# Bilinear corners added by multiply-adds in PSUM, and layer normalisation in one pass over the tokens

## What was changed

`layernorm` makes one pass: TensorE multiplies by identity minus 1/128, which gives the centred values in PSUM (1024 columns at a time); ScalarE squares them; TensorE makes the variances on all 128 partitions; ScalarE makes exp(-0.5 ln(variance + eps)); VectorE multiplies. The rows, the two DMAs and the second pass go. Only the borders of the padded images are zeroed. In `deformable` the nine taps are taken in three thirds. For each tap ScalarE writes corner 0 times its weight to PSUM (9 instructions a chunk), and VectorE adds corners 1, 2 and 3 by one multiply-add each (27 instructions a chunk). Transposes and their copies go by thirds. ScalarE's part for the next image comes after the chunk's scaling. Half the stores of the first table are issued from ScalarE's queue.

```diff
+            dve.wait_ge(const, 16)
+            dve.tensor_scalar(K.centre[:, :], K.ident[:, :], -1.0 / P, None, ALU.add)
...
+    PAIRS = 2
+    TURNS = BLOCKS // (2 * PAIRS)
+
+    def columns(i, q, h):
+        return bass.ds(i * (PAIRS * POS) + q * POS + h * BLK, BLK)
+
...
-                with pe.Fori(0, BLOCKS // TURN) as i:
-                    for h in range(TURN):
-
-                        pe.matmul(mean[h][:, :], K.mean[:, :], K.x[:, columns(i, h)], start=True, stop=True).then_inc(mean_ready, 1)
-                    for h in range(TURN):
-                        pe.wait_ge(squared, i * TURN + h + 1)
-                        pe.matmul(var[h][0:1, :], K.mean[:, 0:1], sq[h][:, :], start=True, stop=True).then_inc(var_ready, 1)
-                pe.wait_ge(gathered, 16)
-                with pe.Fori(0, BLOCKS // TURN) as i:
-                    for h in range(TURN):
-                        pe.wait_ge(normed, i * TURN + h + 1)
-                        pe.nop()
-                        pe.matmul(scale[h][:, :], K.ones[0:1, :], row[:, columns(i, h)], start=True, stop=True).then_inc(spread, 1)
+                with pe.Fori(0, TURNS) as i:
+                    for q in range(PAIRS):
+                        pe.wait_ge(normed, i * PAIRS + q + 1)
+                        for h in range(2):
+                            last = pe.matmul(centre[q][:, h * BLK:(h + 1) * BLK], K.centre[:, :], K.x[:, columns(i, q, h)], start=True, stop=True)
+                        last.then_inc(centred, 1)
+                    for q in range(PAIRS):
+                        pe.wait_ge(squared, i * PAIRS + q + 1)
+                        for h in range(2):
+                            last = pe.matmul(var[q][:, h * BLK:(h + 1) * BLK], K.mean[:, :], sq[q][:, h * BLK:(h + 1) * BLK], start=True, stop=True)
+                        last.then_inc(var_ready, 1)
+                act.preload_act_table_set("natural_log_exp_and_others")
+                act.wait_ge(eps_set, 1)
+                with act.Fori(0, TURNS) as i:
+                    for q in range(PAIRS):
+                        act.wait_ge(centred, i * PAIRS + q + 1)
+                        act.activation(sq[q][:, :], centre[q][:, :], ACT.Square).then_inc(squared, 1)
+                    for q in range(PAIRS):
+                        act.wait_ge(var_ready, i * PAIRS + q + 1)
+                        act.activation(root[q][:, :], var[q][:, :], ACT.Ln, bias=epsilon[:, 0:1]).then_inc(logged, 1)
+                    for q in range(PAIRS):
+                        act.wait_ge(logged, i * PAIRS + q + 1)
+                        act.activation(root[q][:, :], root[q][:, :], ACT.Exp, scale=-0.5).then_inc(inverted, 1)
 
             @block.vector
             def _(dve):
-                dve.memset(deal[:, TILES:TILES + 1], eps).then_inc(zeroed, 1)
+                dve.sem_inc(normed, PAIRS)
+                dve.memset(epsilon[:, :], eps).then_inc(eps_set, 1)
                 if padded:
-                    dve.memset(K.pad[:, :], 0.0).then_inc(zeroed, 1)
-                    dve.wait_ge(zeroed, 2)
-                dve.sem_inc(normed, TURN)
-                with dve.Fori(0, BLOCKS // TURN) as i:
-                    for h in range(TURN):
-                        dve.wait_ge(mean_ready, i * TURN + h + 1)
-                        dve.tensor_tensor(view(i, h), grid(K.x[:, columns(i, h)]), grid(mean[h][:, :]), ALU.subtract).then_inc(centred, 1)
-                dve.wait_ge(rooted, 1)
-                dve.reciprocal(deal[:, 0:TILES], deal[:, 0:TILES]).then_inc(inverted, 1)
-                with dve.Fori(0, BLOCKS // TURN) as i:
-                    for h in range(TURN):
-                        dve.wait_ge(spread, i * TURN + h + 1)
-                        dve.tensor_tensor(view(i, h), view(i, h), grid(scale[h][:, :]), ALU.mult).then_inc(normed, 1)
+                    borders = K.pad[:, :].rearrange("p (b y x) -> p b y x", b=IMAGES, y=PADDED)
+                    for edge in (0, PADDED - 1):
+                        dve.memset(borders[:, :, edge, :], 0.0)
+                        dve.memset(borders[:, :, 1:PADDED - 1, edge], 0.0)
+                with dve.Fori(0, TURNS) as i:
+                    for q in range(PAIRS):
+                        dve.wait_ge(inverted, i * PAIRS + q + 1)
+                        dve.tensor_tensor(view(i, q), grid(centre[q][:, :]), grid(root[q][:, :]), ALU.mult).then_inc(normed, 1)
...
+        acc = [K.bank[g][:, 0:THIRDS * P].rearrange("p (t d) -> p t d", d=P) for g in range(THIRDS)]
+        z_bank = [K.bank[3 + j][:, 0:THIRDS * P].rearrange("p (t n) -> p t n", n=P) for j in range(2)]
+        out_bank, tok_bank, off_conv = K.bank[5][:, 0:GROUP * P], K.bank[6], K.bank[7][0:OFF_ROWS, :]
+        off_bank = K.bank[7][:, 0:CHUNKS * OFF_ROWS].rearrange("p (k r) -> p k r", r=OFF_ROWS)
+        grids = [table.rearrange("(y x) (c d) -> y x c d", x=ANCHORS, d=P) for table in tables]
+
+        def store(eng, b, k, c):
+            y0, x0 = 4 * k + 1 - c // 2, 1 - c % 2
+            eng.dma_start(grids[b][y0:y0 + 4, x0:x0 + SIDE, c, :], tok[:, k, :]).then_inc(table_in[b % 2], 16)
+
         with nc.Block() as block:
             @block.sync
             def _(sp):
-                for to, src in ((w_off, "L0_conv_w_off"), (w_conv, "L0_conv_w_conv")):
-                    sp.dma_start(to[:, :, :] if to is w_off else to[:, :], a[src]).then_inc(loaded, 16)
-                for to, src in ((neg_qy, "neg_qy"), (neg_qx, "neg_qx")):
+                sp.dma_start(w_off[:, :, :], a["L0_conv_w_off"]).then_inc(w_off_in, 16)
+                for to, src in ((neg_qy, "neg_qy"), (neg_qx, "neg_qx"), (w_conv, "L0_conv_w_conv")):
...
+        def store(eng, b, k, c):
+            y0, x0 = 4 * k + 1 - c // 2, 1 - c % 2
+            eng.dma_start(grids[b][y0:y0 + 4, x0:x0 + SIDE, c, :], tok[:, k, :]).then_inc(table_in[b % 2], 16)
...
-                            for c in range(CORNERS):
-                                y0, x0 = 4 * k + 1 - c // 2, 1 - c % 2
-                                sp.dma_start(grid[y0:y0 + 4, x0:x0 + SIDE, c, :], tok[:, k, :]).then_inc(table_in[b % 2], 16)
+                            for c in range(CORNERS if b else 2):
+                                store(sp, b, k, c)
...
                     if n >= SLOTS:
-                        pool.wait_ge(summed, n - SLOTS + 1)
+                        pool.wait_ge(summed, THIRDS * (n - SLOTS + 1))
...
+                pe.wait_ge(loaded, 64)
                 for n in range(N):
                     b, k = n // CHUNKS, n % CHUNKS
                     if k < HALF and b + 1 < IMAGES:
                         front(b + 1, k)
-                    pe.wait_ge(summed, n + 1)
-                    if n:
-                        pe.wait_ge(z_out, n)
-                    for t in range(TAPS):
-                        to = eight[:, t, :] if t < TAPS - 1 else ninth
-                        last = pe.transpose(to, sums[n % 2][:, t, :], K.ident[:, :])
-                    last.then_inc(turned, 1)
+                    for g in range(THIRDS):
+                        m = THIRDS * n + g
+                        pe.wait_ge(summed, m + 1)
+                        if m >= 2:
+                            pe.wait_ge(z_out, m - 1)
+                        for j in range(THIRDS):
+                            last = pe.transpose(z_bank[m % 2][:, j, :], sums[n % 2][:, THIRDS * g + j, :], K.ident[:, :])
+                        last.then_inc(turned, 1)
                     if n % GROUP == 0 and n:
                         contract(n // GROUP - 1)
                 contract(N // GROUP - 1)
...
-                def turned_out(n):
-                    h = n // GROUP
-                    act.wait_ge(turned, n + 1)
+                def first_corner(n, g):
+                    b, k, r = n // CHUNKS, n % CHUNKS, n % SLOTS
+                    if n:
+                        act.wait_ge(summed, THIRDS * (n - 1) + g + 1)
+                    for j in range(THIRDS):
+                        t = THIRDS * g + j
+                        last = act.mul(acc[g][:, j, :], rows[r][:, t, 0, :], weight[b % 2][:, k, t, 0:1])
+                    last.then_inc(scaled, 1)
+
+                def turned_out(n, g):
+                    m, h = THIRDS * n + g, n // GROUP
+                    act.wait_ge(turned, m + 1)
                     if h >= 2:
                         act.wait_ge(conved, h - 1)
                     at = slice((n % GROUP) * P, (n % GROUP + 1) * P)
-                    act.copy(zt[h % 2][:, 0:TAPS - 1, at], eight)
-                    act.copy(zt[h % 2][:, TAPS - 1, at], ninth).then_inc(z_out, 1)
+                    act.copy(zt[h % 2][:, THIRDS * g:THIRDS * (g + 1), at], z_bank[m % 2]).then_inc(z_out, 1)
 
                 for q in range(HALF):
                     tokens(0, q)
+                    act.wait_ge(tok_out, q + 1)
+                    for k in (2 * q, 2 * q + 1):
+                        for c in (2, 3):
+                            store(act, 0, k, c)
```

(102 more changed lines are left out.)

10 lines of the change are left out of this document (2 added, 8 removed).

## The program it belongs to

```python
def _ln_c(v, eps=1e-06):
    m = jnp.mean(v, axis=1, keepdims=True)
    s = jnp.var(v, axis=1, keepdims=True)
    return (v - m) / jnp.sqrt(s + eps)
...
        def _sample_group(img, py, px):
            ...
            y0 = jnp.floor(py)
            x0 = jnp.floor(px)
            wy = py - y0
            wx = px - x0
            ...
            out = gather(y0, x0) * ((1.0 - wy) * (1.0 - wx)) + gather(y0, x0 + 1.0) * ((1.0 - wy) * wx) + gather(y0 + 1.0, x0) * (wy * (1.0 - wx)) + gather(y0 + 1.0, x0 + 1.0) * (wy * wx)
            return jnp.transpose(out, (1, 0, 2, 3))
...
            out = jax.lax.conv_general_dilated(x, w_off, ...) + b_off[None, :, None, None]
            o1, o2, m = jnp.split(out, 3, axis=1)
            ...
            sampled = jax.vmap(jax.vmap(_sample_group))(xg, py, px)
            y = sampled * mask
            y = y.reshape(b, C * KK, H, W)
            return jnp.einsum('bkhw,ok->bohw', y, w_conv)
```

## Baseline

| | |
|---|---|
| time, median of 3 runs (lowest to highest) | 11921.92 us (11919.18 to 11922.45) |
| the profiled execution: its own time, span | 11917.36 us, 11915.2 us |
| busy over the span: PE, DVE, ACT, POOL | 7065.0, 6798.9, 3529.0, 5437.5 us |
| deformable convolution, from its first DMA to its last addition | 89.57 to 1227.11 us |
| there: first gather starts | 135.55 us |
| there: GpSimd's gathers start to start, where nothing holds them | 1.25 us |
| normalisation ahead of the state-space scan, from its table load | 5761.24 to 5829.26 us |
| there: TensorE's first pass for 4 x 512 columns, turn to turn | 7.15 us |
| there: last variance row copied to first spreading matmul | 5793.97 to 5800.76 us |
| granted TensorE clock, mean (1.00 is full speed) | 0.771 |

### Profiler output for the unedited kernel

The page is one execution under the profiler, slowest core; times in us unless marked ns, Lnnn a source line. Parts: engine busy times, 40 slices in busy tenths (PEclk is TensorE's granted clock), DMA queues, the critical chain, the costliest instruction groups (busy, mean ns, idle before and its releaser), DMA issues. The chain is left out here.

```text
span 11915.2 us, 75390 instructions
## 1 busy us (share of the span) xinstructions
PE 7065.0 (59%) x17502; PEld 3052.2 (26%) x17502; DVE 6798.9 (57%) x6952; ACT 3529.0 (30%) x6016; POOL 5437.5 (46%) x3419
## 2 busy tenths in 40 slices
PE   4443898311120000006888887878878887987998
PEld 2222333111110000002233333333333333333333
DVE  4667332588991201123388888888888786323443
ACT  2334231000000000002354554554554553312333
POOL 3445000000067677741188888888888884000000
PEclk7666899555555555558888989989898997988999
DMA  4545000600001122100033333233233331000000
GB/s 129 149 145 162 9 0 2 198 17 0 0 3 7 25 15 20 19 14 7 25 89 88 87 88 87 88 89 89 85 88 89 87 88 45 2 3 15 0 0 14
DMA packets 378845, 645.70 MB, mean 54 GB/s; under 512 B 83136, under 2 KB 152252, under 8 KB 377052
## 3 DMA queue, kind: packets, MB, share of 16 engines
q1 hardware_dynamic: 289084, 476.47, 13.5%
q0 software_dynamic: 89376, 165.16, 6.7%
HBM read 540.07 MB, written 100.81 MB: 54 GB/s over the span
## 5 line engine op out<-in xcount | busy, mean ns | idle before, releaser
L972 POOL TENSOR_TENSOR l2c_state<-l2c_dtx,l2c_b_all 128x1024 f32<-128x1024 f32 x1024 | 2386.9, 2354 | 547.4 <-PE banks L1039 449.1
L1039 PE MATMUL banks<-l2c_state,identity 128*128 128x512 f32 x4096 | 2173.5, 668 | 233.2 <-DVE l2c_state L1274 160.3
L1308 DVE TENSOR_TENSOR_SCAN l2c_state<-banks,l2c_state 128x512 f32<-128x512 f32 x1024 | 1220.5, 1215 | 444.7 <-ACT banks L1206 393.4
L1554 POOL DMA_INDIRECT gatg_rows<-gat_node_rows,gatg_idx x1152 | 1253.3, 1088 | 381.9 <-issue 381.9
L1206 ACT ACTIVATE banks<-l2c_dt,l2c_decay_rate 128x512 f32<-128x512 f32 x2048 | 1327.2, 684 | 239.1 <-DVE l2c_state L1308 234.5
L1308 DVE TENSOR_TENSOR_SCAN l2c_state<-banks,l2c_carry,l2c_state 128x512 f32<-128x512 f32 x1024 | 1253.5, 1270 | 62.4 <-ACT banks L1206 62.0
L1039 PEld LDWEIGHTS banks<-l2c_state,identity 128*128 128x128 f32 x4096 | 854.4, 214 | 1365.0 <-issue 1084.9
L1274 DVE TENSOR_TENSOR l2c_state<-l2c_state,banks 128x1024 f32<-128x1024 f32 x704 | 845.1, 1200 | 199.3 <-PE banks L1057 198.4
L1887 PE MATMUL banks<-identity,gat_runs 128*20 128x128 f32 x128 | 16.7, 300 | 1518.4 <-PEq L1756 1518.4
L981 POOL TENSOR_TENSOR l2c_state<-l2c_state,l2c_c_all 128x1024 f32<-128x1024 f32 x320 | 752.3, 2351 | 107.8 <-DVE l2c_carry L1265 107.8
L356 POOL DMA_INDIRECT l0c_rows<-l0c_table,l0c_idx x576 | 545.5, 947 | 554.1 <-DVE l0c_sums L538 327.7
(11 more groups left out here) (527 smaller groups left out, 10823.0 us busy)
## 6 DMA issues: line engine op xcount, KB each, us to landing
l2c_b_all<-l2c_rows SPq DMA_DIRECT2D x1024, 256.0 KB, 3.3
l2c_c_all<-l2c_rows SPq DMA_DIRECT2D x320, 256.0 KB, 4.4
gat_edge_rows<-gatg_rows SPq DMA_DIRECT2D x1, 49152.0 KB
gatg_rows<-gat_node_rows,gatg_idx POOLq DMA_INDIRECT x1152, 2.9
l0c_table<-l0c_tok SPq DMA_DIRECT2D x256, 64.0 KB
gat_edge_rows<-gate_out SPq DMA_DIRECT2D x9, 1536.0 KB, 5.6
l0c_rows<-l0c_table,l0c_idx POOLq DMA_INDIRECT x576, 3.6
gat_dst_at_start<-gatg_rows SPq DMA_DIRECT2D x1, 8192.0 KB
```

The costliest lines, as they stand in the source:

```text
L972: pool.tensor_tensor(st[k % RING][:, :, :], dtx[c][:, :, :], both(b_all[k % B_SLOTS]), ALU.mult).then_inc(fed, 1)
L1039: last = pe.matmul(y_bank[h][:, :], K.ident[:, :], st[k % RING][:, h, :], start=(d == 0 and k % D_STATE == 0), stop=(k % D_STATE == D_STAT ...
L1308: dve.tensor_tensor_scan(st[k % RING][:, h, :], decay[k % 2][:, h, :], st[k % RING][:, h, :], initial, ALU.mult, ALU.add).then_inc(scanned, 1)
L1554: pool.indirect_dma_start(out=self.rows[j][:, f, :, :].rearrange("p a b -> p (a b)"), out_offset=None, in_=self.node_rows, in_offset=bass. ...
```

## Expected

VectorE and the slots were taken to bound the deformable convolution before, GpSimd's gather issue after. Savings of 325 us there and some 90 us in eight normalisations, together 415 us, gave 11505 us, range 11410 to 11640.

## On the chip

Faster: a run takes 4.1% less time than it did.

The changed kernel takes 11428.82 us (11424.55 to 11433.23, 8 runs) against 11920.55 us (11914.09 to 11925.23, 8 runs) of the kernel before, run beside it: a ratio of 0.9588 (95% interval 0.9577 to 0.9598), 491.7 us less.

A forecast was written before the change was run, and what follows sets the result against it.

The forecast's parts named there:

- What bounds before: Deformable convolution before: VectorE and the slots bound it, 10.5 us of work a chunk, the reduction also waiting for ScalarE.
- The new bound: Deformable convolution after: GpSimd's issue of nine gathers, 11.25 us a chunk, 720 us for 64 chunks; stage 810 us.
- the allowance around it: Deformable convolution, beside the gathers: 40 us start, 25 us first arrival and tail, 25 us contention and stalls at image borders.
- The multiply-adds: Deformable convolution on VectorE: 27 multiply-adds, at most 8.3 us a chunk, from 0.308 us for a similar one.
- The second queue: Start of the deformable convolution: about 40 us, from 46 before, less by the second queue.
- The normalisations: Eight normalisations wholly on the path: about 68 us each before, 57 after, 11 saved each, some 90 over eight.
- The 5 us of start: One-pass normalisation: 5 us added to four turns of 13 us, making 57 us.
- The 13: One-pass normalisation: 13 us taken for each turn, between sums of 11.2 at full clock and 17 at half.
- The range's low side: Whole kernel, low end 11410 us: full clock in the normalisations and gathers without contention.
- The side on which it could have ended: Deformable convolution: multiply-adds of 0.8 us with waits, 22.4 us a chunk, stage 1430, kernel about 12130 us; slower 0.03.

## Looking back

### Why the prediction was right on the side and the range, and where its sum was off

It said 11505 us (11410 to 11640), faster with a chance of 0.95; 11428.82 us was measured. Of 415 us forecast, 492 came.

**The main cause.** In the deformable convolution before the change, VectorE needed 10.6 us for each of the 64 chunks of 128 positions (reduction 8.0, scaling 2.5), less than the 11.25 us in which GpSimd issues the nine gathers of a chunk. What made the stage slow were waits: in seven of the eight images VectorE's reductions stood still (52.0 us in one of them, 345.1 us in all) for ScalarE's scalings, which stood in program order behind copies that waited up to 23 us for TensorE's part for the next image, its offsets and its positions transposed for the table. The stage took 1137.5 us. The change moves those copies behind the scalings and cuts VectorE's work to 7.0 us a chunk; the stage takes 782 us, and the gathers, 9 x 1.25 us a chunk without a gap, set its pace. Either edit alone brings most of this. With only the two lines of the order moved in the kernel before, it went from 11915 to 11613 us, 302 us. With everything changed but the place of those copies (and with the PSUM banks shared out differently, which by itself took 11423 us, as much as the changed kernel), it took 11493 us; taking off the 138 us that the one-pass normalisation is worth, that is 284 us for the new arithmetic (the multiply-adds, the thirds, half of ScalarE's scalings and the second queue, which no run takes apart). Together they brought 352 us, not 586, because both take away the same waits: a reduction that starts late harms only where GpSimd waits for its slot (one of four buffers for gathered rows), and a faster VectorE makes up for the late start. With the new arithmetic under the old order VectorE still stood idle for 296.2 us ahead of its multiply-adds, but GpSimd waited only 65.9 us for the sums, against 327.7 in the kernel before and 0.6 in the changed one. With one gather of nine left out and all arithmetic kept, the changed kernel took another 76 us less, so the gathers are the floor that both edits come near.

The Trainium skill says, in PSUM — Partial Sum Buffer, section "Engine vs sequencer instructions", that the queues of ScalarE and VectorE are strictly first in, first out. The trace before agrees: the 18 scalings start at 570.43 us, behind the copy that had been waiting for TensorE for 17.8 us, although nothing in them needs it: VectorE had read the other half of the same rows at 559.22 us.

**What bounds before: the waits were named, but too much was put on the arithmetic.** The prediction said that VectorE and the slots bound the stage before, with 10.5 us of work a chunk and a wait behind the next image's offsets. It did not price the wait. The price stood in the trace: 14.1 + 19.9 + 6.4 + 11.6 = 52.0 us in one image, and 345.1 us of idle time ahead of the reductions in all. The 10.5 us are below the gathers' 11.25; with the waits mostly gone and the old arithmetic kept, the kernel was already 302 us faster.

**The new bound: right.** 64 x 11.25 = 720 us of gathers were forecast, and GpSimd's wait for sums fell from 327.7 to 0.6 us. The term that was mis-sized is the allowance around it: 40 us for the start, 25 for arrival and tail, 25 for contention and stalls. Measured: 44.2 us from the first DMA to the first gather, 720 us of gathers, some 18 us from the last gather to the end, and nothing for contention. 325 us were forecast for the stage, 356 came.

**The multiply-adds: right as a bound.** The forecast was at most 8.3 us a chunk, 27 times the 0.308 us that an operation of 144 columns took before. They ran at 7.0 us, 0.26 us from start to start, though each is recorded at 0.35 us, so neighbours overlap. The Trainium skill says of the reduction, in VectorE: DVE Perf Modes, section "Rules for kernel authors", that it is "the slowest DVE op" and that one should consider restructuring. Restructuring paid here, but not by a faster operation: the reduction took 8.0 us for 4608 columns, 1.7 ns a column, and the 27 multiply-adds 7.0 us for 3456, 2.0 ns a column. They win because reduction and scaling together covered 6912 columns, in 10.5 us. Even so the new arithmetic was worth 284 us by itself only since it made up for late starts; with the order moved first, it added 50.

**The second queue: less than was taken.** Half the stores of the first table go out from ScalarE's queue. The time from the first DMA to the first gather was forecast to go from 46 to 40 us with it; it went from 46.0 to 44.2.

**The normalisations: mis-sized, 90 us forecast, 137 came (138 with the old form put back).** The prediction took 68 us for each of the eight before and 57 after: four turns of 13 us and 5 us of start. From their first instruction on VectorE to the end of the last product they took 64.8 to 75.7 us before, 69.0 on average, and 48.7 to 54.3 after, 52.2 on average. So the larger error is in the new form, 4.8 us in each, 38 in all, and 8 in all are in the old one. The 5 us of start were too much: the table load runs beside the first matmuls, and the last product of the one before expert layer 0 ends 52.8 us after its start. A turn took 10.7 to 13.6 us. The 13 lay between two sums, 11.2 us with TensorE at full clock and 17 at half, and these do not come out of the terms given for them: from full to half, two matmul groups that go from 1.85 to 3.4 us add 3.1, not 5.8. In the normalisation before expert layer 0 only the centring matmuls slowed, from 3.7 to 6.6 us, and the turn grew from 10.7 to 13.6. The range's low side asked for full clock in the normalisations and gathers without contention; only the second came, and still the time lies near the low side, because the start and the allowances were too large.

In the old form the prediction took one normalisation, with 68.0 us, for all. Three of the eight also zero the whole padded image, 7.76 us ahead of the first centring, and took about 75 us; of the other five, four took 65. Before convolution 1 the zeroing stood on the path:

```profile
1891.74 7.76 DVE L181 MEMSET normed<- 128x9248 f32 x1 [1.90 <-issue]
1900.10 2.48 DVE L187 TENSOR_TENSOR normed<-x_act,banks 128x512 f32 x4 [0.59 <-DVE normed L181]
```

The change zeroes only the borders. The stage that begins with this normalisation gained 20.5 us, and the one that begins with the normalisation before expert layer 0, which has no borders, 10.9 us. No run changes the zeroing alone.

**The side on which it could have ended: it did not.** A multiply-add of 0.8 us with its wait would have made the kernel slower; with two of other taps between one and the next that needs it, they followed each other at 0.26 us.

### What to carry to other kernels

Before arithmetic is made cheaper, add up the waits that end at one engine's queue: a copy for the next round that stands ahead of this round's work holds all of it, and moving two lines gave 302 of 352 us here. Two edits that shorten the same chain do not add up; the floor under both (the gathers, 9 x 1.25 us a chunk) tells what they can give together. An engine's work per round says little until it is set beside the other engines' work per round: VectorE's 10.6 us were under the gathers' 11.25 already. A stage that is held up in some rounds only can be helped by making the other rounds faster, as the new arithmetic under the old order shows (284 us), as long as buffers let the producer run ahead.

### What was not expected of the hardware

In the one-pass normalisation TensorE idles 3.6 us between turns, and after most of these pauses its granted clock was lower. Stretches of the normalisation before expert layer 0, after the change: the first turn, then the start and the rest of the second and of the fourth turn (busy times, granted clock, DMA share, GB/s).

```profile
848.30:855.50 7.20, 7.13 (x16) 2.96 (x16) 0.00 (x0) 4.09 (x5) 0.00 (x0) 1.00 0.00 1
859.00:862.40 3.40, 3.35 (x4) 1.51 (x5) 1.04 (x1) 0.00 (x0) 0.00 (x0) 0.50 0.00 0
862.40:869.10 6.70, 6.64 (x13) 2.53 (x11) 0.00 (x0) 3.19 (x4) 0.00 (x0) 0.82 0.00 0
886.20:889.60 3.40, 3.34 (x4) 1.51 (x5) 1.05 (x1) 0.00 (x0) 0.00 (x0) 0.50 0.00 0
```

The first turn follows busy matmuls of the stage before and has the full clock, 2.4 GHz. Each of the three later turns here begins at 0.50, 1.2 GHz, for the 3.4 us after the idle time. Their centring matmuls take 6.6 us where the first turn's take 3.7, and a turn takes 13.6 us, from one start of the products to the next (857.69 to 871.27), where the first takes 10.7 from its first matmul to the second turn's (848.32 to 859.05):

```profile
848.32 3.70 PE L145 MATMUL banks<-x_act,centre_matrix 128*128 x8 [1.79 <-DVEq L170]
...
857.69 2.36 DVE L180 TENSOR_TENSOR normed<-banks,l0t_root 128x1024 f32 x2 [9.53 <-ACT l0t_root L166]
859.05 6.55 PE L145 MATMUL banks<-x_act,centre_matrix 128*128 x8 [3.61 <-DVE normed L180]
...
871.27 2.36 DVE L180 TENSOR_TENSOR normed<-banks,l0t_root 128x1024 f32 x2 [11.23 <-ACT l0t_root L166]
872.64 6.58 PE L145 MATMUL banks<-x_act,centre_matrix 128*128 x8 [3.60 <-DVE normed L180]
```

The pause alone does not decide it. In the kernel's first normalisation the second turn's centring matmuls came after the same 3.62 us of idle time and still ran at full clock (1.00 from 27.08 to 30.70 us); the third turn's took 5.4 us and the fourth's 6.5.

```profile
27.08 3.69 PE L145 MATMUL banks<-x_act,centre_matrix 128*128 x8 [3.62 <-DVE normed L180]
...
37.83 5.39 PE L145 MATMUL banks<-x_act,centre_matrix 128*128 x8 [3.61 <-DVE normed L180]
...
50.27 6.47 PE L145 MATMUL banks<-x_act,centre_matrix 128*128 x8 [3.62 <-DVE normed L180]
```

The gathers did not slow down when they came without a pause and the DMA engines moved 232 GB/s in place of 155 (some 200 us of the stage in each trace): GpSimd was busy 0.947 us with each before, 0.948 us after.
